# A fused graph network with a recurrence: statistics taken from PSUM, recurrence tiles begun inside the graph layers, a split last tile, and another order in each turn of the scores

## The diff under test

1. Hidden layer: the batchnorm statistics are taken by VectorE from PSUM, without the bias (added to the mean later), and ScalarE's copy with bias waits for them. Second layer: the statistics are taken from PSUM too, in front of VectorE's copy; the last tile's copy comes after the statistics are aggregated.
2. The first four tile steps of the recurrence (`HEAD`) go into the last turns of the graph layers, on banks chosen for it.
3. In two turns of the scores a sigmoid of a constant follows the square root on ScalarE.
4. Half 0 of the softmax is loaded one store earlier.
5. The last output tile is worked on in two halves, with a store for each.
6. In each turn of the scores `turn_x` stands in front of `project` (TensorE), `copy_x` in front of `high` (ScalarE), `x_low` in front of `low` (VectorE).
7. Several semaphores of the setup are merged into one.

```diff
             def on_act(act):           # hidden layer
                 def copy_hidden(t, s, j, at):
                     for k in range(2):
-                        act.wait_ge(hid_done, 2 * t + k + 1)
+                        act.wait_ge(stat_done, 2 * t + k + 1)
                         act.activation(HP[:, k, ds(t * TC, TC)], pHid[s][k][:, :], ACT.Identity,
                                        bias=vec[:, V_B1 + k:V_B1 + k + 1]).then_inc(hp_done, 1)
                 in_turns(NT, [(0, copy_mix), (1, copy_hidden)])
...
                 def stats(t, s, j, at):
                     for k in range(2):
-                        dve.wait_ge(hp_done, 2 * t + k + 1)
-                        dve.bn_stats(st1[:, k, t, :], HP[:, k, ds(t * TC, TC)]).then_inc(stat_done, 1)
+                        dve.wait_ge(hid_done, 2 * t + k + 1)
+                        dve.bn_stats(st1[:, k, t, :], pHid[s][k][:, :]).then_inc(stat_done, 1)
                 in_turns(NT, [(0, low), (1, stats), (0, vectors), (0, count_lower)])
...
                 def stats(t, s, j, at):      # second layer
-                    dve.wait_ge(op_done, t + 1)
-                    dve.bn_stats(st2[:, t, :], tile_of(OP, t)).then_inc(stat_done, 1)
+                    dve.wait_ge(out_done, t + 1)
+                    dve.bn_stats(st2[:, t, :], pOut[s][:, :]).then_inc(stat_done, 1)
...
-                in_turns(NT, [(1, stats), (0, copy), (0, take_small), (0, count_ends)])
+                in_turns(NT, [(0, stats), (0, copy), (0, take_small), (0, count_ends)])
...
                 def root(t, s, j, at):       # scores, ScalarE
                     n2.root(act, t, s)
+                    if t < 2:
+                        act.activation(spare_gate[:, t:t + 1], eps[:, :], ACT.Sigmoid)
...
+                return in_head(visit, 16), lambda: [(0, in_tail(visit, over(visit)))]    # recurrence, TensorE
...
-                    if t == 8:
+                    if t == 7:
                         load_scores(0)
...
+                cells_head, cells_body = cells_pe(pe)
+                in_turns(NT, conv + turn_others + after(LAYERS_AT, layers + cells_head))
+                (cells,) = cells_body()
...
-                in_turns(NT, [cells, project, turn_x, gather, once(19, halves[0].total, pe), once(15, halves[0].turn, pe), turn,
+                in_turns(NT, [cells, turn_x, project, gather, once(19, halves[0].total, pe), once(15, halves[0].turn, pe), turn,
...
-                              apply3, high, root, copy_x, leaky, copy_s, copy_y, root3])
+                              apply3, copy_x, high, root, leaky, copy_s, copy_y, root3])
...
-                in_turns(NT, [finish, forget, once(15, halves[0].scan, dve), renew, low, once(19, halves[0].divide, dve),
+                in_turns(NT, [finish, forget, once(15, halves[0].scan, dve), renew, x_low, low, once(19, halves[0].divide, dve),
...
-                              once(23, halves[1].scan, dve), x_low, stats2, weigh, keep_logs])
+                              once(23, halves[1].scan, dve), stats2, weigh, keep_logs])
```

More of the change, by code:

```diff
@@ L438, in adj_resnorm_kernel @@
         early_chain, affine_chain = sem("early_chain"), sem("affine_chain")
-        ident_ok, ones_ok, adjT_sb, vec_ok, hat_ok = (sem(n) for n in ("ident_ok", "ones_ok", "adjT_sb", "vec_ok", "hat_ok"))
+        ident_ok, front_sb = sem("ident_ok"), sem("front_sb")
+        ONES_SB, DIAG_SB, DEG_SB, ADJ_T_SB, SCALED_SB, HAT_T_SB, VEC_SB = range(1, 8)
         mix_done, hid_done, low_done, hp_done, turned_ps, turned_sb, sorted_ps, edges_sb, rank_ok, perm_ok = (
@@ L444, in adj_resnorm_kernel, with affine @@
         weights_ps, weights_sb, high_chain, lw_split = (sem(n) for n in ("weights_ps", "weights_sb", "high_chain", "lw_split"))
-        def affine(dve, link, mv, aff, gamma, beta, aff_ok):
+        def affine(dve, link, mv, aff, bias, gamma, beta, root_done, aff_ok):
+            link(dve.tensor_tensor(mv[:, :, 0], mv[:, :, 0], bias, ALU.add))
+            dve.wait_ge(root_done, 1)
             link(dve.reciprocal(aff[:, :, 1], aff[:, :, 0]))
@@ L455, in setup @@
             adj_in, w1_in, vec_in = (sem(n) for n in ("adj_in", "w1_in", "vec_in"))
-            front_ps, norm_ok, deg_ok, deg_root, scaled_ok = (
-                sem(n) for n in ("front_ps", "norm_ok", "deg_ok", "deg_root", "scaled_ok"))
+            front_ps, deg_root = sem("front_ps"), sem("deg_root")
             ADJ_T, COLS, W1_T, HAT_T, VEC = range(1, 6)
@@ L809, in copy, with keep @@
                 def copy(t, s, j, at):
+                    if t < NT - 1:
+                        keep(t, s)
+                def keep(t, s):
                     dve.wait_ge(out_done, t + 1)
@@ L1194, in on_dve @@
                 return [(1, agg_low), (6, low), (4, a2), (2, a1), (2, sum_picked)]
-            return on_pool, on_pe, on_act, on_dve
+            return on_pool, on_pe, on_act, on_dve, agl_done, h1p_done
         def recurrence():
-            pG = BANK[0:4], (BANK[4], BANK[7], BANK[5], BANK[6])
+            SETS = (0, 1, 2, 3), (4, 7, 5, 6)
+            HEAD_BANKS = (0, None, 2, 3), (4, None, 0, 2), (3, None, 4, 0), (2, None, 3, 4)
+            HEAD = len(HEAD_BANKS)
             lo_done = cell_lo_done
@@ L1280, in recurrence, with in_head, stage, act_on @@
                 for q, g in enumerate(ts.gates):
-                    bank = ts.slot if n < ONE_SET else 1, g
-                    BANK_READ[n, g] = reads.get(bank, 0)
-                    reads[bank] = ts.g + q + 1
+                    BANK_READ[n, g] = reads.get(ts.at[g], 0)
+                    reads[ts.at[g]] = ts.g + q + 1
+            def in_head(visit, first):
+                def stage(n):
+                    def act_on(t, s, j, at):
+                        if t == 0:
+                            visit(STEPS[n], STEPS[n - 1] if n else None)
+                    return act_on
+                return [(first + n, stage(n)) for n in range(HEAD)]
             def over(visit):
-                for n in range(TAIL):
-                    visit(STEPS[n], STEPS[n - 1] if n else None)
+                for n in range(HEAD, TAIL):
+                    visit(STEPS[n], STEPS[n - 1])
                 return STEPS[TAIL - 1:]
@@ L1306, in visit @@
                         pe.wait_ge(lw_split, PARTS)
+                        pe.wait_ge(layers_agl_done, NT)
+                        pe.wait_ge(layers_h1p_done, NT - 1)
+                    elif ts.n == 1:
+                        pe.wait_ge(layers_h1p_done, NT)
                     if ts.pi == 0:
-                        pe.wait_ge(h_low_done, GT if ts.n < GT else NT)
+                        pe.wait_ge(h_low_done, GT if ts.n < HEAD else NT)
                     if ts.needs:
@@ L1320, in visit @@
                         for i, (w, h) in enumerate(parts):
-                            ins = pe.matmul(cols(ts.banks[g], ts), w, h, start=(i == 0), stop=(i == len(parts) - 1))
+                            ins = pe.matmul(cols(BANK[ts.at[g]], ts), w, h, start=(i == 0), stop=(i == len(parts) - 1))
                         ins.then_inc(gate_ps, 1)
-                return [(0, in_tail(visit, over(visit)))]
+                return in_head(visit, 16), lambda: [(0, in_tail(visit, over(visit)))]
             def on_act(act):
@@ L1354, in visit, with body, first @@
                     other_gates(ts)
[L1355 to L1362, removed]
+                def body():
+                    last = over(visit)
+                    def first(ts, prev):
+                        first_gates(ts)
+                        if prev is last[0]:
+                            cell_tanh(prev)
+                    return [(1, in_tail(lambda ts, prev: cell_tanh(ts), last)), (0, in_tail(first, last)),
+                            (0, in_tail(lambda ts, prev: other_gates(ts), last))]
+                return in_head(visit, 17), body
             def on_dve(dve):
@@ L1408, in visit, with body, first @@
                             finish(prev)
[L1409 to L1416, removed]
+                def body():
+                    last = over(visit)
+                    def first(ts, prev):
+                        forget(ts)
+                        if prev is last[0]:
+                            finish(prev)
+                    return [(1, in_tail(lambda ts, prev: finish(ts), last)), (0, in_tail(first, last)),
+                            (0, in_tail(lambda ts, prev: renew(ts), last))]
+                return in_head(visit, 17), body
             return on_pe, on_act, on_dve, len(ORDER), sum(len(gates(step)) for _, _, step in ORDER), group_ends
@@ L1602, in output_layer @@
             o_out = [late_scope.sem(f"o_out{i}") for i in range(2)]
+            last_ps, last_y, last_o, last_z, last_act, last_dve = (
+                late_scope.sem(n) for n in ("last_ps", "last_y", "last_o", "last_z", "last_act", "last_dve"))
+            pLast = BANK[0]
             def stores(sp):
                 def store(t, s, j, at):
```

(66 more changed lines are left out.)

58 lines of the change are left out of this document (30 added, 28 removed).

## The program it belongs to

```python
# x [64, 128, 128], adj [128, 128]; all float32
x = layernorm(x + L0(x, adj))
#   agg = A_hat @ x;  h = relu(batchnorm(agg @ W1.T + b1));  out = batchnorm(h @ W2.T + b2)
#   (both batchnorms over all 64*128 rows)
x = layernorm(x + L1(x, adj))      # diag, upper and lower part of adj, each with its own W
x = layernorm(x + L2(x, adj))
#   two graph layers, then 4 LSTMs over windows of 1, 2, 3, 4 time steps;
#   each writes its last state back into h, and the next reads it
x = layernorm(x + L3(x, adj))      # edge scores of 4 heads, softmax over the edges of a source, sum, @ W_out.T
```

## Baseline

| what | us |
|---|---|
| time, median of 3 | 631.73 |
| the profiled execution's own time; its span in the trace | 632.14; 630.3 |
| busy: TensorE (PE), VectorE (DVE), ScalarE (ACT), GpSimd (POOL) | 600.9, 514.0, 471.7, 163.2 |
| hidden layer, 16.00 to 32.00: PE, DVE, ACT busy | 16.00, 14.82, 13.72 |
| 64.00 to 80.00, second layer: PE, DVE busy | 16.00, 13.90 |
| end of the hidden layer: last statistics end; first matmul of the second layer | 47.79; 50.98 |
| 470.00 to 490.00 (recurrence into scores): PE busy | 14.98 |
| table loads of ScalarE in 463.4 to 482.8: seven, each | 1.28 |
| scores, 500.00 to 510.00: PE, DVE, ACT busy | 10.00, 9.38, 8.99 |
| PE waiting for the softmax's scan (DVE `run`, L202), in all | 2.9 |
| 620.00 to 630.30 (last tile): PE busy | 2.33 |

### One profiled run, no edit

How to read it: one execution, slowest core, us unless ns; L and a number is a source line. 1 busy time by engine, 2 the same in 40 slices (tenths; PEclk the granted TensorE clock), 3 DMA queues, 4 the chain that set the end, 5 groups by cost and what they waited for, 6 DMA issues and landing times.

```text
span 630.3 us, 11300 instructions
## 1 busy us (share of the span) xinstructions
PE 600.9 (95%) x3806; PEld 519.4 (82%) x3806; DVE 514.0 (82%) x1443; ACT 471.7 (75%) x870; POOL 163.2 (26%) x259
## 2 busy tenths in 40 slices
PE   7999979999999999999999999999996998999994
PEld 5884469999989986788899899887776887888894
DVE  4997869888578869999898887877889897758995
ACT  3888778888774478888788676666589898856765
POOL 3224429898662000000000000000224765300000
PEclk9999989999999999999999999999998999999998
DMA  5443012111000000000000000000000000001222
GB/s 146 136 119 99 2 42 60 52 51 35 2 2 1 1 1 1 2 0 1 2 1 1 2 1 1 1 2 0 1 1 2 3 6 13 4 14 51 69 68 84
DMA packets 32784, 16.93 MB, mean 27 GB/s; under 512 B 1964, under 2 KB 32728, under 8 KB 32728
## 3 DMA queue, kind: packets, MB, share of 16 engines
q1 hardware_dynamic: 31672, 15.69, 8.7%
q10 hardware_dynamic: 1056, 0.52, 0.3%
HBM read 11.76 MB, written 4.46 MB: 26 GB/s over the span
## 4 chain that ended last, share of the span: by engine, by line
PE 83%; ACT 7%; DVE 6%; issue 2%; DMA 1%; SPq 1%; POOL 0%; ACTq 0%
PE banks L1321 35%; PE banks L966 6%; PE banks L741 4%; PE banks L1634 3%; PE banks L608 3%; PE banks L1516 2%; PE banks L1141 2%; PE banks L1505 2%; PE banks L1647 2%; PE banks L1131 2%; PE banks L1113 2%; PE banks L947 2%; PE banks L948 2%; PE banks L949 2%; ACT G L1331 2%
## 5 line engine op out<-in xcount | busy, mean ns | idle before, releaser
L1331 ACT ACTIVATE G<-banks,lstm_b 128x512 f32<-128x512 f32 (+1 forms) x252 | 152.9, 636 | 49.3 <-PE banks L1321 40.1
L1321 PE MATMUL banks<-T_hi,WT_hi 128*128 128x512 f32 (+1 forms) x252 | 94.8, 376 | 1.2 <-DVE S_lo L1378 0.6
L1321 PE MATMUL banks<-T_lo,WT_hi 128*128 128x512 f32 (+1 forms) x252 | 93.8, 372 | 0.0
L1321 PE MATMUL banks<-T_hi,WT_lo 128*128 128x512 f32 (+1 forms) x252 | 93.8, 372 | 0.0
L1453 POOL TENSOR_TENSOR hs<-T_hi,T_lo 128x512 f32<-128x512 f32 x16 | 21.4, 1339 | 260.3 <-DVE T_lo L1378 252.2
L1370 DVE TENSOR_TENSOR G<-G 128x512 f32<-128x512 f32 (+1 forms) x72 | 46.9, 652 | 15.9 <-ACT G L1337 14.6
L120 DVE BATCH_NORM_STATS2 n_st<-z 128x6 f32<-128x128 f32 x256 | 55.9, 281 | 2.2
L1321 PEld LDWEIGHTS banks<-T_hi,WT_hi 128*128 128x128 f32 x252 | 47.3, 188 | 10.9 <-ACT G L1331 1.1
L1321 PEld LDWEIGHTS banks<-T_hi,WT_lo 128*128 128x128 f32 x252 | 47.5, 188 | 8.3
L1321 PEld LDWEIGHTS banks<-T_lo,WT_hi 128*128 128x128 f32 x252 | 47.4, 188 | 7.2
L1321 PE MATMUL banks<-S_hi,WT_hi 128*128 128x512 f32 (+1 forms) x144 | 51.9, 361 | 0.0
(11 more groups left out here) (248 smaller groups left out, 1569.0 us busy)
## 6 DMA issues: line engine op xcount, KB each, us to landing
xs_c<-in_x_dram SPq DMA_DIRECT2D x16, 256.0 KB, 2.8
out_dram<-os_ SPq DMA_DIRECT2D x16, 256.0 KB, 2.3
xs_a<-in_x_dram SPq DMA_DIRECT2D x14, 256.0 KB, 2.9
Wn<-in_L_gnn_Wih_dram SPq DMA_DIRECT2D x4, 256.0 KB, 3.6
score_rows<-sT SPq DMA_DIRECT2D x64, 4.0 KB
Wn<-in_L_gnn_Whh_dram SPq DMA_DIRECT2D x3, 256.0 KB, 5.0
xs_a<-in_x_dram ACTq DMA_DIRECT2D x2, 256.0 KB, 4.0
eT<-score_rows SPq DMA_DIRECT2D x2, 128.0 KB, 2.0
```

The costliest lines, as they stand in the source:

```text
L1321: ins = pe.matmul(cols(ts.banks[g], ts), w, h, start=(i == 0), stop=(i == len(parts) - 1))
L1331: act.activation(cols(G[:, ts.slot, g, :], ts), cols(ts.banks[g], ts), ACT.Tanh if g == G_ else ACT.Sigmoid, bias=lstm_b[:, 4 * ts.pi + g: ...
```

## A guess before measuring

TensorE was taken to bound nearly every stage, with two cycles binding turns: 631.7 + 16.4 + 7.1 + 0.8 - 2 - 1.7 = 652.3 us, taken as 651.5, range 643 to 658.

## Measured

Slower: a run takes 3.6% more time than it did.

The changed kernel takes 655.62 us, median of 4 runs (652.86 to 656.63), against 631.81 us for the kernel before on the same chip (4 runs, 631.04 to 634.84). The ratio is 1.0361, 95% interval 1.0312 to 1.0409: about 22.8 us slower.

A forecast was written before the change was run, and what follows sets the result against it.

The forecast's parts named there:

- the two large terms: Hidden layer and scores: each tied into a cycle walked once per turn, 16.4 us and 7.1 us slower in the sum.
- The hidden layer's loop: Hidden layer: ScalarE's copies and VectorE's low part and statistics form a cycle; turn 2.28 to 3.47 us, border 16.4 us later.
- The scores' loop: Scores: turning of x before the next projection puts GpSimd's rows into the turn; 4.47 to 5.36 us, stage 7 us slower.
- Recurrence steps inside the graph layers: Graph layers: the recurrence begun inside them hides a table load and ScalarE's ramp, about 2 us back.
- The second layer: Second layer: statistics stand between TensorE and the release of its bank, about 0.8 us slower, border included.
- The split last tile: End of the output layer: splitting the last tile gives about 1.7 us.
- Table loads: Recurrence: one hidden load is within the 2 us back; on the other side, loads count within some 10 us gained.
- The way to the other side: Hidden layer and scores: neither cycle binds; borders, table loads, softmax wait give some 10 us, 621 us; faster by over 0.2%: 0.06.

## Afterwards

### Why the kernel is slower, and where the prediction's terms missed

The main cause is two loops that the change closed between the instruction lists of the engines, each to be walked once per turn. They cost 10.5 us in the hidden layer and 12.6 us in the scores. The smaller losses, 2.5 us at the end of the graph layers and 1.1 in the output layer, are about made up by a softmax half loaded earlier (2.6) and the split last tile (1.8). Putting ScalarE's copy one turn later alone brings the hidden turn from 3.13 back to 2.28 us and the whole kernel from 3.6% to 1.75% above the kernel before; putting the old order of the scores back alone brings their turn from 5.28 to 4.47 us and the kernel to 1.4% above it. With both put right, and the moved recurrence steps put back too, the kernel takes 628.06 us, 0.7% less than the kernel before.

The prediction was 651.5 us, 643 to 658; measured were 655.62. The direction and the mechanisms of the two large terms were read rightly, but the sum came out near partly by luck, because misses cancelled: 5.9 us too many for the hidden layer and 0.8 for the second, against 2.8 too few for the scores, 4.5 for the recurrence steps and 1.1 for the output turns.

- **The hidden layer's loop: right, mis-sized.** Said: the turn goes from 2.28 to 3.47 us, 16.4 us in all with the shorter border at the end. Measured: 3.13 us (3.12 on average) and 10.5. The prediction added the full durations of ScalarE's copy of the mix, VectorE's low part, two statistics and ScalarE's second copy, 0.59 + 0.69 + 1.39 + 0.69. In the trace after, an instruction starts about 0.6 us behind the one before it on the same engine although it lasts 0.69: VectorE's low part starts at 30.06 and its statistics at 30.67, two statistics take 1.29, not 1.39, and the next copy of the mix starts 0.60 us behind the second copy. In the loop such starts count, and the full duration only where another engine waits for the end. Over the 14 turns this is 14 x 0.35 = 4.9 of the 5.9 us that were said too many. Of the rest, 0.4 is that the first of the 14 took 2.70 us and not 2.28 before the change, and 0.3 that from the last copy of the mix to the second layer the time fell by 0.6 us instead of 0.3; 0.2 is an earlier start of the layer. The rival that the reading from PSUM itself is slow is excluded, since it stays in the kernel whose turn is 2.28 us. Why the copy must wait at all: the Trainium skill, PSUM — Partial Sum Buffer, "PSUM bank collisions raise a hardware error", says that ScalarE and VectorE mustn't read the same bank and quadrant at once. No run here shows that.
- **The scores' loop: right, and near in size.** Said: the turn goes from 4.47 to 5.36 us, 7 us with everything else in the stage (its terms, 10.7 + 1 - 2.9 - 1.5, make 7.3, and the sum took 7.1). Measured: 5.28 us, and 9.8. That TensorE's order alone does it was shown on the kernel before: with the turning of x put in front of the projection (`turn_x`, `project`) and nothing else changed it ran 11.9 us slower. That GpSimd's rows are a link of the loop was shown by leaving two of its four rows out of the changed kernel: 11.5 us less. The step that failed is a small term: the prediction let the start and end of the stage give 1.5 us. In fact from the first projection to the third it takes 14.8 us where it took 12.3, 2.5 more; the nine turns behind them take 47.5 against 40.6, 6.9 more; and from there to the output layer's first gather it is 26.2 against 25.8: the wait for the softmax's scan falls from 2.9 us to 0.4 there, but the turns are longer. At the start one of the first turnings, at 495.82 us, waits 4.2 us for GpSimd, because the tail of the recurrence and a table load on ScalarE stand ahead of the shift that GpSimd needs; before, the longest wait there was 3.7 us, for `x_low`. With the old order put back alone the start takes 12.0 us, so its loss comes from the order as well; which of the items in front of the shift makes it was not tried.
- **Recurrence steps inside the graph layers: wrong in sign.** Said: 2 us back, for a table load and ScalarE's ramp. Measured: 2.5 us lost in the traces (3.4 by the times, with intervals that overlap). The step that failed is that these four steps were counted as work hidden elsewhere. Before, they stood behind the graph layers and were what TensorE did while ScalarE and VectorE finished the last tile. With them moved in front, the fifth step waits 2.9 us for that tile's low part, which itself came late, since VectorE's list now held the steps' work ahead of it (the low part began 1.21 us after the high part was there, before it was 0.03); and the idle time is followed by a lower clock, 0.66 over 250 to 255 us. With the steps put back the wait is gone, and from the graph layers' last aggregation to the last product with a recurrence state it is 259.7 us instead of 262.2 (259.9 before the change). How the 2.5 us divide between the wait and the clock was not measured.
- **The second layer: no loss.** Said: 0.8 us slower. Its start is 10.5 us late and its end 10.6, and the graph layers' aggregation behind it 10.8: VectorE's two instructions per tile fit in TensorE's turn.
- **The split last tile: right.** Said: 1.7 us. From the last combination to the end it is 9.4 us before and 7.6 after.
- **Missed: the output layer's turns.** From the first gather to the last combination they take 67.2 us against 66.1; a steady turn takes 3.74 us where it took 3.62. In ScalarE's list the change put the wait for the output product in front of the wait for the combination, and in TensorE's list the wait for the free bank in front of the wait for ScalarE's copy; ScalarE idles 0.37 us before that copy where it idled 0.20. That the order of the waits does it was only argued; it wasn't tried.
- **Table loads: off the path.** ScalarE's loads fell from 16 to 14 in all. Both were saved in the recurrence's tail, where the kernel before has eight between 463.4 and 482.8 us (the table above says seven). From the last aggregation of the first graph layer to the first projection of the scores the changed kernel without the moved steps takes 260.7 us and the kernel before 260.6, so up to there they were worth nothing that shows. Behind it they can be worth little: with the old order of the scores it takes 12.0 us from the first projection to the third with the saved loads, and 12.3 in the kernel before.
- **The way to the other side** (the waits are met a turn ahead, 621 us) didn't come true. With the three costly parts taken out together the rest of the change gives 4.5 us, not 10. In the trace, where the span falls by 3.8, the scores with the softmax half loaded earlier give 2.8, the split tile 1.8 and the recurrence 0.3, and the output turns take 1.1 back. The second layer begins 0.8 us earlier there (50.2 against 51.0), 0.2 of it from the start; but the graph layers' last aggregation comes at 215.5 us in both, so nothing of it reaches the end.

### What to carry to other kernels

Where engines work through ordered lists, draw the waits of one turn as a graph and look for a path that begins and ends at the same place of a later turn: its length, divided by the turns that it spans, is a lower bound for the turn, however idle each engine looks. Adding a wait, or moving an item to the front of a list, is free only if that is no longer than the busiest engine's turn. Moving the consumer one turn later opened the loop of the hidden layer here, with the turn back at 2.28 us; it needs buffers that can stay full for that turn. And before work is pulled forward to hide a ramp, ask what that work itself was hiding.

### What the runs showed of the hardware

- Instructions on ScalarE and VectorE of 512 elements per partition last 0.69 us in the records, but follow one another at about 0.6 us when nothing is waited for: two copies in 1.29 us in the kernel after, two in 1.39 in the kernel before, where each copy waited for TensorE's half and each statistics for ScalarE's, which came 0.70 us apart.
- After TensorE had idled 2.9 us (busy 2.53 of 5 us) its granted clock was 0.66 over the next 5 us, that is part of them at 1.2 GHz instead of 2.4, and the first matmul of 512 columns there took 0.80 us, where the median of its line is 0.39. In the kernel with only the order of the scores put back the same wait was followed by 0.50 over 5 us (251 to 256). The Trainium skill, TensorE: Matmul & The Clock Gate, Part 1 ("What's actually happening"), describes a gate with a half and a full rate that follows how busy the array has been; the 0.50 there and the 1.00 of most stretches agree with the two levels.
- The table load on ScalarE lasts 1283 ns in every row. Except for the first load of the kernel, it starts within 0.02 us of the end of the instruction before it, and the activation behind it starts at once (load at 483.15, square root at 484.44). The Trainium skill, ScalarE: Activation LUTs, "What ACT_TABLE_LOAD costs", gives the same 1283 ns for the load, and with a drain of about 1380 ns a total of about 2.66 us for a switch; in these traces a switch took about 1.3 us and no such drain stands in ScalarE's rows.
